# A recurrent stage between two expert layers: one order of steps for all engines, or one for each, with the batches staggered

**Profiler page.** The page is one execution under the profiler, slowest core; times in us unless marked ns, Lnnn a source line. Parts: engine busy times, 40 slices in busy tenths (PEclk is TensorE's granted clock), DMA queues, the critical chain, the costliest instruction groups (busy, mean ns, idle before and its releaser), DMA issues. The chain is left out here.

```text
span 616.2 us, 9625 instructions
## 1 busy us (share of the span) xinstructions
PE 522.9 (85%) x3287; PEld 384.8 (62%) x3287; DVE 417.8 (68%) x1239; ACT 259.1 (42%) x451; POOL 218.9 (36%) x239
## 2 busy tenths in 40 slices
PE   4878698998999998899989869789898986768893
PEld 2668596875555654555548758678648934355693
DVE  5697739438786797687636796967548545784581
ACT  4664142314665664566764334532303207320130
POOL 2070624430322232123234352737431631327154
PEclk9889999998999999899999998979999999765997
DMA  6040646623425215132343313213021120111200
GB/s 201 29 134 4 199 136 170 190 77 125 134 79 173 86 63 162 37 97 87 130 161 148 121 36 105 69 54 117 26 66 42 41 85 1 34 41 49 78 28 30
DMA packets 42207, 56.16 MB, mean 91 GB/s; under 512 B 5842, under 2 KB 22768, under 8 KB 41904
## 3 DMA queue, kind: packets, MB, share of 16 engines
q1 hardware_dynamic: 40112, 51.73, 26.8%
q0 software_dynamic: 2048, 3.83, 1.9%
HBM read 40.77 MB, written 15.07 MB: 91 GB/s over the span
## 5 line engine op out<-in xcount | busy, mean ns | idle before, releaser
L906 DVE TENSOR_REDUCE tile_max<-ps 128x4 f32<-128x512 f32 x160 | 101.3, 683 | 27.1 <-PE ps L1274 14.1
L634 ACT ACTIVATE sil<-ps 128x512 f32<-128x512 f32 x72 | 43.0, 598 | 107.8 <-PE ps L1161 107.7
L1159 PE MATMUL ps<-xh,wuh 128*128 128x512 f32 x144 | 65.6, 455 | 15.6 <-DVE pair L893 10.0
L651 ACT ACTIVATE arena_f<-ps 128x512 f32<-128x512 f32 x112 | 61.6, 599 | 30.0 <-PE ps L1290 29.6
L1274 PE MATMUL ps<-arena_r,qrow 128*128 128x512 f32 x160 | 66.7, 429 | 4.2 <-DVE tile_max L906 3.2
L1290 PE MATMUL ps<-arena_r,krow 128*128 128x512 f32 x160 | 69.4, 446 | 1.0 <-issue 0.7
L519 POOL TENSOR_TENSOR xs<-veps,mhalf 128x4 f32<-128x4 f32 x24 | 24.9, 1040 | 121.1 <-DVE veps L797 121.1
L1421 PE MATMUL ps<-maskb,identb 128*128 128x512 bf16 x247 | 61.0, 408 | 6.9 <-ACT mgb L609 5.5
L1161 PE MATMUL ps<-xl,wuh 128*128 128x512 f32 x144 | 59.8, 416 | 0.0
L1160 PE MATMUL ps<-xh,wul 128*128 128x512 f32 x144 | 59.8, 415 | 0.0
L542 POOL TENSOR_SCALAR_AFFINE_SELECT arena_f<-arena_f 128x512 f32<-128x512 f32 x32 | 20.3, 634 | 100.8 <-ACT arena_f L651 100.8
(11 more groups left out here) (203 smaller groups left out, 1185.9 us busy)
## 6 DMA issues: line engine op xcount, KB each, us to landing
xf<-cw_rows SPq DMA_DIRECT2D x44, 256.0 KB, 3.7
cwb_own<-cw_rows SPq DMA_DIRECT2D x20, 256.0 KB, 3.9
arena_f<-in_w SPq DMA_DIRECT2D x2, 2048.0 KB, 10.0
qrow<-q_rows SPq DMA_DIRECT2D x16, 192.0 KB
arena_r<-k_rows SPq DMA_DIRECT2D x64, 48.0 KB
krow<-k_rows SPq DMA_DIRECT2D x16, 192.0 KB
arena_r<-q_rows SPq DMA_DIRECT2D x64, 48.0 KB
disp<-empty SPq DMA_DIRECT2D x2, 1056.0 KB, 8.4
```

The source lines that it names most:

```text
L634: sc.activation(sil[:, n % 2, :], GU[n % 2][:, 0, :], ACT.Silu).then_inc(silu_done, 1)
L651: sc.activation(pt[k][:, :, P * (t - k):P * (t - k) + P], src, ACT.Exp, scale=DH ** -0.5).then_inc(exp_done, 1)
L906: v.tensor_reduce(tile_max[g % 2][:, t, k, :], src, X, ALU.max).then_inc(max_done, 1)
L1159: pe.matmul(dst, ah, bh, start=start, stop=False)
```

**Old kernel.**

| | us |
|---|---|
| median of 3 runs | 619.07 (615.04 to 620.02) |
| the profiled execution, time / span | 617.93 / 616.2 |
| recurrent stage and router, from the reload of x to the last scatter issued | 497.75 to 572.6 |
| PE / DVE / ACT / POOL busy over the span | 522.9 / 417.8 / 259.1 / 218.9 |

**Computes.**

```python
x = x + 0.5 * _L0_ffn_ref(_layernorm(x), ...)    # 16 experts, dense
x = x + _L0_attn_ref(_layernorm(x), ...)
x = x + 0.5 * _L0_ffn_ref(_layernorm(x), ...)
x = x + 0.5 * _L1_ffn_ref(_layernorm(x), ...)    # 8 experts, tokens dispatched
x = x + _L1_attn_ref(_layernorm(x), ...)         # recurrent
x = x + 0.5 * _L1_ffn_ref(_layernorm(x), ...)

def _L1_attn_ref(x, Wa, Wx, ba, bx, Lam):
    rt = sigmoid(x @ Wa.T + ba)
    it = sigmoid(x @ Wx.T + bx)
    a = exp(-8.0 * softplus(-Lam) * rt)
    b = sqrt(1.0 - a * a) * (it * x)
    # h_t = a_t * h_(t-1) + b_t over the 512 steps; returns all h_t

def _L1_ffn_ref(x, wg, w1, b1, w2, b2):
    gates = softmax(xt @ wg)
    mask1 = one_hot(argmax(gates), E)
    pos = sum((cumsum(mask1, axis=0) - 1) * mask1, axis=1)
    keep = pos < C                               # C = tokens / experts = 256
    slot = expert_idx * C + clip(pos, 0, C - 1)
    # tokens go to their slots, relu(x @ w1 + b1) @ w2 + b2 per expert, and back times the gate
```

**Patch.** Each engine gets its own order of the stage's steps (RG_PE, RG_ACT, RG_DVE, RG_POOL) in place of the single one, with the batches staggered: batch 0 and 1 reach their square roots and scans, and start the next norm, before the gates of batches 2 and 3 are computed. The semaphore of the gates counts each half, and the copy of x for the product is a step of its own. The sigmoid is written as (1 + tanh(z/2)) / 2: exp takes the half in its scale and bias, the product with x adds the 1, and the other half goes into the root, sqrt(0.25 - 0.25 a^2). The square moves from GpSimd to ScalarE, which also clamps the root's argument at zero by a Relu. The norm's small buffer has four slots in place of two, and the next sublayer's batches all use the third pair of split buffers. In the router the base of an expert's slots comes from the winning weight (8 - e) by arithmetic, which takes out a product and a reduction. The filler matmuls in front of YT of batch 0 and T of the last norm's batches 0 and 1 are gone, and those in front of the experts' first transpose are 34 in place of 46 and wait for the last tanh.

```diff
-        veps = sb("veps", [P, 2, TB])
+        veps = sb("veps", [P, 4, TB])
...
-        RG_ORDER = ("S0 S1 A0 T0 A1 S2 T1 G0 A2 S3 T2 G1 A3 T3 G2 G3 I0 I1 I2 E0 E1 E2 E3 I3 H0 H1 Y0 H2 Y1 s0 H3 "
-                    "s1 Y2 a0 t0 Y3 a1 s2 t1 r0 a2 m0 c0 s3 n0 p0 t2 r1 m1 a3 c1 n1 p1 t3 r2 m2 c2 n2 p2 "
-                    "r3 m3 c3 n3 p3").split()
-        NAMES = {"Y": "YT", "s": "S", "a": "A", "t": "T", "r": "R1", "m": "m1", "c": "C", "n": "m2", "p": "m3"}
-        for i, (name, b) in enumerate(RG_ORDER):
-            put("rg", i, NAMES.get(name, name), ST_M1 if name.islower() else ST_RG, int(b))
-            if name == "p":
-                for t in range(TB * int(b), TB * int(b) + TB):
-                    put("rg", i, "D", ST_M1, t)
-
-        def beside(key, i):
-            return side.get((key, i), ())
-
-        KEYS = [("pre", 11), ("f0", NF + 2), ("at", len(STEPS)), ("f1", NF + 2), ("m0", 8), ("rg", len(RG_ORDER)),
+        RG_PE = ("T0 T1 G0 G1 T2 T3 YT0 G2 YT1 G3 t0 r0 t1 c0 YT2 r1 c1 t2 YT3 r2 c2 t3 r3 c3")
+        RG_ACT = ("h0 f0 h1 f1 u0 e0 u1 q0 e1 v0 w0 q1 h2 v1 f2 w1 h3 f3 u2 e2 q2 v2 w2 k0 u3 e3 q3 k1 x0 v3 w3 "
+                 "x1 k2 x2 k3 x3")
+        RG_DVE = ("S0 S1 A0 S2 A1 L0 A2 L1 S3 I0 A3 I1 H0 L2 H1 L3 Y0 s0 Y1 s1 a0 I2 a1 l0 H2 m0 I3 n0 l1 p0 Y2 "
+                 "s2 m1 H3 a2 n1 p1 l2 Y3 s3 m2 a3 n2 p2 l3 m3 n3 p3")
+        RG_POOL = ("P0 P1 P2 P3 o0 o1 D0 D1 D2 o2 D3 D4 D5 o3 D6 D7 D8 D9 D10 D11 D12 D13 D14 D15")
+        RG_NAMES = {"T": ("T", ST_RG), "G": ("G", ST_RG), "YT": ("YT", ST_RG), "t": ("T", ST_M1), "r": ("R1", ST_M1),
+                    "c": ("C", ST_M1), "h": ("T", ST_RG), "f": ("F", ST_RG), "u": ("G", ST_RG), "e": ("E", ST_RG),
+                    "q": ("E2", ST_RG), "v": ("E3", ST_RG), "w": ("H", ST_RG), "k": ("T", ST_M1), "x": ("m1", ST_M1),
+                    "S": ("S", ST_RG), "A": ("A", ST_RG), "L": ("T", ST_RG), "I": ("I", ST_RG), "H": ("H", ST_RG),
+                    "Y": ("YT", ST_RG), "s": ("S", ST_M1), "a": ("A", ST_M1), "l": ("T", ST_M1), "m": ("m1", ST_M1),
+                    "n": ("m2", ST_M1), "p": ("m3", ST_M1), "P": ("S", ST_RG), "o": ("S", ST_M1), "D": ("D", ST_M1)}
+        for engine, order in (("pe", RG_PE), ("act", RG_ACT), ("dve", RG_DVE), ("pool", RG_POOL)):
+            for i, word in enumerate(order.split()):
+                name = word.rstrip("0123456789")
+                put("rg_" + engine, i, *RG_NAMES[name], int(word[len(name):]))
+        RG_STEPS = max(len(order.split()) for order in (RG_PE, RG_ACT, RG_DVE, RG_POOL))
+
+        def beside(key, i, engine):
...
+            return side.get((key if key != "rg" else "rg_" + engine, i), ())
...
-        part = {op: 2 if op[0] == ST_M0 else op[1] % 2 for op in norms}
+        part = {op: 2 if op[0] in (ST_M0, ST_M1) else op[1] % 2 for op in norms}
...
-            def square(b):
-                sl = slice(S * b, S * b + S)
-                pool.wait_ge(rg_a, b + 1)
-                pool.tensor_tensor(rr[:, sl], aa[:, sl], aa[:, sl], ALU.mult).then_inc(rg_a2, 1)
...
-                ins = sc.copy(xh[part[st, b]][:, :], rows_t)
-                if st == ST_RG:
-                    ins = sc.copy(xf[:, S * b:S * b + S], rows_t)
-                ins.then_inc(xt_hi, 1)
+                sc.copy(xh[part[st, b]][:, :], rows_t).then_inc(xt_hi, 1)
...
+                    if name == "F":
+                        sc.copy(xf[:, S * n:S * n + S], bank(("T", ST_RG, n))).then_inc(rg_x, 1)
+                    sl = slice(S * n, S * n + S)
                     if name == "G":
+                        if n == 0:
+                            sc.wait_ge(lam_done, 1)
                         sc.wait_ge(rg_mm, n + 1)
                         for k, dst in ((0, rr), (1, ii)):
-                            ins = sc.activation(dst[:, S * n:S * n + S], GU[n % 2][:, k, :], ACT.Sigmoid,
-                                                bias=vec[:, V_BA + k:V_BA + k + 1])
-                        ins.then_inc(rg_sig, 1)
+                            sc.activation(dst[:, sl], GU[n % 2][:, k, :], ACT.Tanh, bias=half_bias[:, k:k + 1],
+                                          scale=0.5).then_inc(rg_tanh, 1)
                     if name == "E":
-                        sl = slice(S * n, S * n + S)
-                        if n == 0:
-                            sc.wait_ge(lam_done, 1)
-                            sc.wait_ge(rg_sig, B)
-                            sc.wait_ge(misc, at["T", ST_RG, B - 1] + 1)
-                        sc.activation(aa[:, sl], rr[:, sl], ACT.Exp, scale=c8[:, 0:1]).then_inc(rg_a, 1)
+                        sc.wait_ge(rg_tanh, 2 * n + 1)
+                        sc.activation(aa[:, sl], rr[:, sl], ACT.Exp, bias=c4[:, 0:1], scale=c4[:, 0:1]).then_inc(rg_a, 1)
+                    if name == "E2":
+                        sc.wait_ge(rg_a, n + 1)
+                        sc.activation(rr[:, sl], aa[:, sl], ACT.Square).then_inc(rg_a2, 1)
+                    if name == "E3":
+                        sc.wait_ge(rg_a2, n + 1)
+                        sc.activation(rr[:, sl], rr[:, sl], ACT.Relu, bias=quarter[:, 0:1], scale=-0.25).then_inc(rg_pos, 1)
                     if name == "H":
-                        sl = slice(S * n, S * n + S)
-                        sc.wait_ge(rg_a2, n + 1)
-                        sc.activation(rr[:, sl], rr[:, sl], ACT.Sqrt, bias=one[:, 0:1], scale=-1.0).then_inc(rg_sq, 1)
+                        sc.wait_ge(rg_pos, n + 1)
+                        sc.activation(rr[:, sl], rr[:, sl], ACT.Sqrt).then_inc(rg_sq, 1)
...
-                if L >= 2:
-                    v.wait_ge(ln_rstd, L - 1)
-                v.tensor_scalar(veps[:, L % 2, :], xs[:, TB * b:TB * b + TB, R_RSTD], EPS, None,
+                if L >= 4:
+                    v.wait_ge(ln_rstd, L - 3)
+                v.tensor_scalar(veps[:, L % 4, :], xs[:, TB * b:TB * b + TB, R_RSTD], EPS, None,
...
+                if st == ST_RG:
+                    v.wait_ge(rg_x, b + 1)
...
-                        v.wait_ge(rg_sig, n + 1)
-                        did(v.tensor_tensor(ii[:, sl], ii[:, sl], xf[:, sl], ALU.mult))
+                        v.wait_ge(rg_tanh, 2 * n + 2)
+                        did(v.scalar_tensor_tensor(ii[:, sl], ii[:, sl], 1.0, xf[:, sl], ALU.add, ALU.mult))
                     if name == "H":
                         sl = slice(S * n, S * n + S)
-                        if n == 0:
-                            settle()
+                        settle()
                         v.wait_ge(rg_sq, n + 1)
                         link(v.tensor_tensor(ii[:, sl], ii[:, sl], rr[:, sl], ALU.mult))
...
+                if router_step(st, b):
+                    v.wait_ge(oh_done, router_step(st, b))
                 ni = cst[:, C_NI8:C_NI8 + E1].unsqueeze(1).broadcast_to(wide)
                 link(v.scalar_tensor_tensor(wt[:, 0:w, :], lg[:, 0:w, :], 0.0, ni, ALU.is_ge, ALU.mult))
-                link(v.tensor_reduce(t_wm[:, 0:w], wt[:, 0:w, :], X, ALU.max))
-                v.tensor_tensor(ohb[:, bl, :], wt[:, 0:w, :], each(t_wm), ALU.is_equal).then_inc(oh_done, 1)
-                v.wait_ge(oh_done, router_step(st, b) + 1)
-                e256 = cst[:, C_E256:C_E256 + E1].unsqueeze(1).broadcast_to(wide)
-                link(v.tensor_tensor(we[:, 0:w, :], ohb[:, bl, :], e256, ALU.mult))
-                did(v.tensor_reduce(t_base[:, 0:w], we[:, 0:w, :], X, ALU.add))
+                link(v.tensor_reduce(t_wm[b % 2][:, 0:w], wt[:, 0:w, :], X, ALU.max))
+                v.tensor_tensor(ohb[:, bl, :], wt[:, 0:w, :], each(t_wm[b % 2]), ALU.is_equal).then_inc(oh_done, 1)
...
-                link(v.tensor_tensor(wt[:, 0:w, :], before, ohb[:, bl, :], ALU.mult))
+                link(v.tensor_tensor(we[:, 0:w, :], before, ohb[:, bl, :], ALU.mult))
                 v.engine_nop().then_inc(misc_free, 1)
-                link(v.tensor_reduce(t_pos[:, 0:w], wt[:, 0:w, :], X, ALU.add))
-                did(v.tensor_tensor(t_slot[:, 0:w], t_pos[:, 0:w], t_base[:, 0:w], ALU.add))
+                link(v.tensor_reduce(t_pos[:, 0:w], we[:, 0:w, :], X, ALU.add))
+                did(v.scalar_tensor_tensor(t_slot[:, 0:w], t_wm[b % 2][:, 0:w], -float(CAP), t_pos[:, 0:w], ALU.mult, ALU.add))
                 link(v.tensor_scalar(t_off[:, 0:w], t_pos[:, 0:w], float(CAP), 2.0 * E1 * CAP, ALU.is_ge, ALU.mult))
-                v.tensor_tensor(idx_s[:, bl], t_off[:, 0:w], t_slot[:, 0:w], ALU.add).then_inc(idx_done, 1)
+                v.scalar_tensor_tensor(idx_s[:, bl], t_off[:, 0:w], float(E1 * CAP), t_slot[:, 0:w],
+                                       ALU.add, ALU.add).then_inc(idx_done, 1)
...
             LEAD = {("T", ST_F0, 0): 8, ("T", ST_M0, B - 1): 16, ("R1", ST_M0, B - 1): 5, ("C", ST_M0, B - 1): 4,
-                    ("XT", 0, 0): 48, ("T", ST_RG, 0): 56, ("T", ST_RG, 1): 8, ("YT", ST_RG, 0): 32,
-                    ("T", ST_M1, 0): 18, ("T", ST_M1, 1): 6, ("XT", 1, 0): 46}
```

(46 more changed lines are left out.)

**Forecast.** It took a chain through VectorE ending in GpSimd's sixteen scatters as the bound; last scatters ending near 564.3 instead of 572.6 us gave 8 us off, the low clock perhaps giving back 1 to 2: 611.5 us, range 607 to 617.

**Effect.** New time over old: 0.9875, so faster.

| | before | after |
|---|---|---|
| median, us | 620.34 | 613.17 |
| ratio of after to before, 95% interval | | 0.9875 (0.9851 to 0.990) |
| span of the profiled execution | 616.2 | 608.3 |
| first statistics of the stage | 500.50 | 500.68 |
| first / last indices of the router written | 551.45 / 565.56 | 535.70 / 558.67 |

A forecast was written before the change was run, and what follows sets the result against it.

The forecast's parts named there:

- The train and its new end: Router scatters: end set by first indices plus about 20 us; after the change scatters wait for indices, about 8 us off.
- The end of the stage: Router scatters: first indices near 538 us, last near 559 instead of 565.56, last four scatters end near 564.3 instead of 572.6.
- VectorE idles some 4 us before the first root and little after: VectorE in the stage, new orders laid out with measured durations: idle some 4 us before the first root, little after.
- the layout: New engine orders laid out with measured durations, ScalarE's extra passes and loads counted inside; last four scatters end near 564.3 us.
- At least three more table loads: ScalarE in the stage: at least three more table loads of 1.28 us, counted inside the layout.
- The strongest way to the other side: ScalarE: separate tanh and exp tables, five more loads (6.4 us), cold expert matmuls, near 621 us; slower by over 1% 0.08.
- The low clock's 1 to 2 us: ScalarE's projections for batches 2 and 3 may run at low TensorE clock, fewer fillers; may give back 1 to 2 us.
- The router's two instructions less: VectorE's router: two small steps dropped per batch, about 0.2 us each, 1.6 us in all.

**Why the prediction was right, and where its steps missed.**

The prediction said that the stage was held by a train of sixteen scatters starting at the first batch's indices, that staggering would turn this into a wait for the last batch's indices, and that about 8 us would go there, of which a low TensorE clock might give back 1 to 2: 611.5 us, range 607 to 617. Measured: 613.17 us, ratio 0.9875 (0.9851 to 0.990) to the 620.34 us of before. The train and its new end were right; the table loads, VectorE's idle time and the place and size of the low clock's cost were not, and part of the agreement is luck, as said below.

**The main cause is the staggered order, together with tanh in the sigmoid's place.** With the old order put back on all engines (and with it the old split buffers), the rest of the change kept, and the 46 fillers that the kernel before has in front of the experts, the stretch from the first statistics to the read back of the experts' tokens took 71.66 us, against 64.91 in the changed kernel and 73.31 before, and the whole kernel 618.74 us beside 619.62. So with the rest of the change in place the order is worth 6.75 of the 8.40 us that the stage lost, and the rest in the old order 1.65. But the order needs its partner: with Sigmoid in place of Tanh and the new order kept, the stretch took 71.71 us. The first product with a square root, which VectorE's work waits for, came 15.9 us after the first statistics in the changed kernel, 24.7 with the old order and 21.1 with Sigmoid.

**The end of the stage.** The prediction had the first indices near 538 us, the last near 559, the last four scatters done near 564.3. They came at 535.70 and 558.67, and the last scatter ran from 563.42 to 564.39. The step from "first indices plus sixteen scatters" to "last indices plus four" is what the trace shows: GpSimd waits 2.04, 1.24 and 2.12 us for the indices of batches 1, 2 and 3, and computes two powers of the norm in between, where it had no gap before but 0.30 us of issue. The sixteen scatters take 27.7 us in place of 20.2, and so 15.8 us won at the first batch became only 8.2 us at the end.

**"VectorE idles some 4 us before the first root and little after": the second half missed.** Windows of the changed kernel, up to the first root's product and from there to the last indices (length, then busy PE, PEld, DVE, ACT, POOL, granted clock, DMA):

```profile
500.68:516.59 15.91, 10.27 (x50) 5.78 (x48) 12.06 (x56) 9.23 (x15) 4.50 (x4) 0.95 0.12 34
```

```profile
516.59:558.83 42.24, 24.20 (x135) 20.38 (x136) 33.17 (x124) 20.83 (x32) 16.54 (x16) 0.58 0.14 45
```

It idled 15.91 - 12.06 = 3.85 us in the first, as forecast, but 42.24 - 33.17 = 9.07 us in the second, of which 4.7 us in three pieces were waits for the router's products. The last indices still came when forecast (558.67 against 559), so the layout, whose single durations are not on record, must have counted up to 9 us of work in that stretch that was not there: two errors that offset each other. That is luck. One of the waits was not foreseen at all: the variance of the next norm of batch 2 was ready at 537.98 us, but GpSimd works in order and had three scatters in front, so the power ran at 540.49 us and VectorE, idle for 0.88 us by then, scaled at 541.77.

**"At least three more table loads": it was two.** An ACT_TABLE_LOAD brings ScalarE the table of its next function; in every trace here it takes 1.28 us. The stage has six loads in place of four. The first tanh at 509.41 us needed none, since the router's exp of the sublayer before had left its table active, and each exp after a tanh needed none either. By the Trainium skill, page "ScalarE: Activation LUTs", section "Table sets: the hidden batching unit", exp and tanh stand in one table set and sigmoid in another; the traces agree, as with Sigmoid in place of Tanh the stage had twelve loads.

**The strongest way to the other side** was that tanh and exp want separate tables: five more loads, ending near 621 us. That did not come, as said above. The changed kernel with Sigmoid in place of Tanh had six more loads than with Tanh: 620.38 us beside 621.26, ratio 0.9972 (0.9932 to 1.0011), its stage 6.8 us longer. So loads on ScalarE do reach the end of the stage. But six of them eat the gain rather than turn it into a loss; four stand ahead of the first root, which is 5.2 us later, and not only the roots of batches 2 and 3, as the case had it. Matmuls at the low clock in the expert layer did not come either: with Sigmoid the granted clock there was 1.00 throughout, and the layer took 36.29 us beside 35.88 before.

**The low clock's 1 to 2 us** were put on the projections (the gate products) of batches 2 and 3. Batch 2's did run partly at the half clock (0.63 us a matmul in place of 0.40), but the cost lies mainly in the router's products. With filler matmuls in TensorE's idle gaps of the stage these stood 0.11 us apart in place of 0.21, VectorE's wait for them fell from 4.7 to 1.7 us, and the stage was 2.3 us shorter. The step named the right cause, at the wrong place and somewhat small. It was also counted on top of a layout that ended at 564.3 us; the last scatter ended at 564.39 with the low clock's cost already in it. So the layout was too slow elsewhere by about those 2.3 us (a part of the work just said that was not there), and the time came out near the forecast for that reason.

**The router's two instructions less** were counted as 1.6 us of VectorE's time. With the product and the reduction put back and the new order kept, the stage was 1.49 us longer: with the last indices setting the end, each batch's share counts. The old order was held by the first batch's indices, so there only the first batch's share could have counted; that was not run by itself.

Not tried: the square put back on GpSimd. What ScalarE's eight extra passes cost by themselves stays open.

**What to carry to other kernels.**

Where a chain ends in a fixed-pace train (here scatters at 1.28 us), an earlier first item wins only until the train has to wait for its last items; work out both ends, first item plus the whole train and last item plus its own part, and take the later. Before staggering stages that use different ScalarE functions, count the table loads of the new order: the whole change took 8.4 us off the stage with tanh, and 1.6 with the sigmoid in its place. And when a stage changes its length, fillers that bridge the wait behind it must be sized again: here, gaps of 1.7 us and more before the experts' first transpose were followed by a lower clock.

**What the runs showed of the hardware.**

- The granted clock after an idle gap of TensorE. Gaps of 0.75, 0.94 and 1.07 us in front of the experts' first transpose left it at 1.00 and the expert layer at 36.2 to 36.6 us; gaps of 1.72, 1.91 and 3.55 us were followed by a stretch at the lower level (mean 0.86, 0.84 and 0.78 over ten us), and the expert layer took 1.4, 1.4 and 2.3 us more than the changed kernel's 36.22. Twice only the number of fillers in front was raised: the gap went from 3.55 to 0.94 us and the layer from 38.52 to 36.56, and from 1.91 us to none and from 37.64 to 35.94. For the gap of 1.72 us that was not tried. A further gap of 1.52 us before the second transpose is in every one of them.
- A table switch cost 1.3 us of ScalarE's time here, no more: Relu ended at 514.55 us, the load ran from 514.57 to 515.85, the root started at 515.86. The Trainium skill, page "ScalarE: Activation LUTs", section "What ACT_TABLE_LOAD costs", gives 1283 ns for the load, which the trace has to the digit, and about 1380 ns of drain beside it, which this trace does not show.
- The Trainium skill, page "ScalarE: Activation LUTs", section "Table sets: the hidden batching unit", advises to run all exps and then all roots. The old order with tanh did that, with two loads in the stage, and its stage was 6.75 us longer than that of the order that alternates and has six. The measurement decides: the four loads more were outweighed by the first root's product coming 8.8 us earlier. Loads are not free for that: six more of them, with Sigmoid, lengthened the stage by 6.8 us.
- GpSimd's order is a wait of its own: a power of 1.25 us, ready to run at 537.98 us, stood behind scatters that each hold the engine about 1.28 us and ran at 540.49.
- The stage was entered at 500.68 us in the profiled execution of the changed kernel, and at 502.17 and 502.46 in those of the two kernels with fillers in the stage, though the instructions ahead of it are the same. A difference of two spans under 2 us says little; lengths within the stage repeat better (71.63 and 71.66; 62.63 and 62.68).
